# Attention projection on Trainium2: heads of four pairs moved from slots into 128 dense rows

**Profile.** One profiled execution on the slowest core, in us unless ns is written; L12 is line 12 of the kernel. 1 busy time (PEld: TensorE's weight loads), 2 busy tenths in 40 slices (PEclk: granted clock), 3 DMA queues, 4 the chain that ended last, 5 costly groups with the idle time before them and its releaser, 6 DMA issues. The chain is left out here.

```text
span 2393.2 us, 48146 instructions
## 1 busy us (share of the span) xinstructions
PE 2047.1 (86%) x17661; PEld 1737.5 (73%) x17662; DVE 1053.8 (44%) x2434; ACT 790.3 (33%) x1414; POOL 715.3 (30%) x1020
## 2 busy tenths in 40 slices
PE   6999985997696988999985999983999986699993
PEld 4777773996475986767763899972776865599993
DVE  4654545222554334645556222216564546522223
ACT  1341432443112321440431444434252241133334
POOL 3242323342101003232432344432243141334442
PEclk9999995999796998999985999995999996699997
DMA  4222207112004002212325211112323125111114
GB/s 125 47 46 46 47 20 219 32 39 63 19 0 150 18 3 41 36 32 46 55 61 176 89 39 39 38 43 70 50 49 54 22 46 172 55 40 39 39 39 135
DMA packets 64312, 142.38 MB, mean 59 GB/s; under 512 B 23957, under 2 KB 48393, under 8 KB 62888
## 3 DMA queue, kind: packets, MB, share of 16 engines
q0 software_dynamic: 36448, 75.22, 13.9%
q1 hardware_dynamic: 27720, 65.17, 9.0%
HBM read 83.92 MB, written 25.07 MB: 46 GB/s over the span
## 5 line engine op out<-in xcount | busy, mean ns | idle before, releaser
L1303 PE MATMUL pH_f<-xT_f,own_f 96*128 96x128 f32 (+3 forms) x3840 | 489.1, 284 | 2.2 <-DVE xT_f L1380 2.2
L1303 PEld LDWEIGHTS pH_f<-xT_f,own_f 96*128 96x128 f32 (+1 forms) x3840 | 472.9, 194 | 3.8 <-DVE xT_f L1380 3.8
L521 DVE TENSOR_REDUCE nm_a<-banks_a 98x2 f32<-98x392 f32 x576 | 298.7, 560 | 171.2 <-PE banks_a L670 171.0
L1313 PE MATMUL pY_f<-w,hT_f 128*128 (+1 forms) x2112 | 370.5, 326 | 3.3 <-DVE y_f L1392 2.3
L1313 PEld LDWEIGHTS pY_f<-w,hT_f 128*128 128x128 f32 (+1 forms) x2112 | 340.4, 186 | 4.5 <-issue 4.5
L466 ACT ACTIVATE pr_a<-banks_a 98x784 f32<-98x784 f32 x288 | 235.5, 819 | 278.9 <-PE banks_a L713 178.0
L1352 ACT ACTIVATE hT_f<-pH_f 128x384 f32<-128x384 f32 (+1 forms) x336 | 165.3, 492 | 477.1 <-PE pH_f L1303 477.1
L1269 POOL DMA_INDIRECT expert_rows_out<-y_f,dst x144 | 142.2, 987 | 432.0 <-DVE y_f L1392 423.2
L670 PE MATMUL banks_a<-ka_a,qa_a 48*98 48x196 f32 x2304 | 253.0, 337 | 13.3 <-DVE nm_a L521 12.2
L697 PE MATMUL banks_a<-qa_a,ka_a 49*98 49x196 f32 x2304 | 228.5, 333 | 5.2 <-ACT pr_a L466 3.9
L670 PEld LDWEIGHTS banks_a<-ka_a,qa_a 48*98 48x98 f32 x2304 | 178.1, 161 | 66.1 <-DVE nm_a L521 50.3
(11 more groups left out here) (213 smaller groups left out, 2306.3 us busy)
## 6 DMA issues: line engine op xcount, KB each, us to landing
w<-in_L_w_dram SPq DMA_DIRECT2D x6, 4608.0 KB
qa_a<-bias_a POOLq DMA_DIRECT2D x144, 98.0 KB
got_f<-expert_rows_out SPq DMA_DIRECT2D x40, 294.0 KB
qa_a<-qk_a POOLq DMA_DIRECT2D x72, 98.0 KB
ka_a<-qk_a POOLq DMA_DIRECT2D x72, 98.0 KB
expert_rows_in<-xn POOLq DMA_DIRECT2D x12, 588.0 KB, 29.4
inv_a<-inverses POOLq DMA_DIRECT2D x132, 52.1 KB, 2.1
rel<-in_L_rel_dram SPq DMA_DIRECT2D x3, 1792.0 KB
```

Source lines behind the costliest of these rows:

```text
L521: dve.tensor_reduce(nm[:, g % 2, hh, j], banks[0:T, score_bank(u, hh), 0:DUO].rearrange("p (t k) -> p t k", t=2), AX.X, ALU.max, negate=Tr ...
L1303: ins = pe.matmul(pH[:, k % 2, g, j * rows:(j + 1) * rows], own[0:kk, k % 2, kt, f:f + P], xT[0:kk, k % 2, kt], start=kt == 0, stop=kt == 1)
L1313: ins = pe.matmul(pY[:, t * C:(t + 1) * C], hT[:, k % 2, j, t * r:(t + 1) * r], w2[:, bass.ds(e * (KF * C) + j * C, C)], start=j == 0, sto ...
```

**Timings so far.**

| what | value |
|---|---|
| median of three runs | 2395.89 us |
| the profiled execution's own time | 2395.0 us |
| its span | 2393.2 us |
| mean granted TensorE clock | 0.909 |
| PE busy | 2047.1 us (86%) |
| DVE busy | 1053.8 us (44%) |
| ACT busy | 790.3 us (33%) |
| POOL busy | 715.3 us (30%) |
| projection matmuls L748, PE busy | 100.2 us in 1152 instructions |
| wait of DVE L553 (residual) for L748 | 44.2 us in 24 waits |

**Computes.**

```python
qkv = x.reshape(b, n, dim) @ qkv_w + qkv_b          # layer 0: weights transposed, LoRA on q and v
attn = einsum('bqc,bkc->bqk', q * SCALE, k) + rel_h + rel_w
attn = softmax(attn, axis=-1)
out = einsum('bqk,bkc->bqc', attn, v)               # per head, 16 channels
out = out.transpose(...).reshape(b, h, w, dim)      # 12 heads side by side: 192 channels
x = x + out @ proj_w + proj_b
```

**Patch.** Once a pair p below 4 is scaled, `gather_heads` copies it by four transfers from `oT` into a new tile `heads`, whose 128 partitions are the 8 heads of the four pairs side by side, with all images along the free axis. One matmul per bank half then projects four pairs (`project_rows`); pairs 4 and 5 are projected from slots as before, and the bias row moves to pair 4. The copies are issued by GpSimd behind the inverses of the next pair, and that of the last chunk's pair 3 by SyncE. In the last chunk the dense matmuls of the first two groups stand ahead of the wait for the last scaling.

```diff
--- before.py
+++ after.py
@@ -60,6 +60,7 @@
     return n + n % 2
 
 
+DENSE = 4
 MAX_ROWS = tiles_bound(2, E) * P
 
 
@@ -91,7 +92,7 @@
         self.eid = sb("eid", [1, MAX_ROWS // P], I32)
         self.wqk = sb("wqk", [KC, 2, 2 * C])
         self.wv = sb("wv", [KC, 2, C])
-        self.wo = sb("wo", [P, PAIRS, C])
+        self.wo = sb("wo", [P, 1 + PAIRS - DENSE, C])
         self.qkb = sb("qkb", [P, QKT])
         self.vb = sb("vb", [T, C])
         self.rel8 = sb("rel8", [P, 2, GRID, P])
@@ -302,7 +303,7 @@
         "sums_stored", "sums_in", "sums_inverted", "inverses_stored", "inverses_in", "heads_scaled"))
     s_onehot, s_ones, s_zero, s_weights = sem("onehots_set"), sem("ones_set"), sem("inverses_zeroed"), sem("keys_scaled")
     s_last, s_tail, s_stats = sem("projected"), sem("residual_added"), sem("stats_taken")
-    s_last_inv = sem("last_sums_inverted")
+    s_last_inv, s_dense, s_dense_last = sem("last_sums_inverted"), sem("heads_in_rows"), sem("last_heads_in_rows")
     s_step, s_var, s_rstd = sem("stats_step"), sem("variance"), sem("rstd")
 
     with ExitStack() as ctx:
@@ -321,6 +322,7 @@
         turned = sb("turned", [4 * GROUP, 2, T])
         pr = sb("pr", [T, PROBS, 2, DUO])
         oT = sb("oT", [P, PAIRS, CT // 2])
+        heads = sb("heads", [P, CT])
         inv = sb("inv", [P, CT // 2])
         sums = sb("sums", [T, 2 * CT // T])
         banks = ctx.enter_context(nc.psum_tensor(f"banks_a{layer}", [P, 8, 512], F32))
@@ -380,6 +382,19 @@
                         ins = put(dst[:, :, :, at:at + count], src[rows, 0:count * CHUNK * GRID].rearrange("p (w i h) -> p i h w", w=count, i=CHUNK))
                 ins.then_inc(done, 1)
 
+        def gather_heads(eng, c, p, done):
+
+            P_ = c * PAIRS + p
+            eng.wait_ge(s_scaled_o, DUOS * (P_ + 1))
+            if c and p == 0:
+                eng.wait_ge(s_side, 3 * CHUNK)
+            to = heads[:].rearrange("p (g o t) -> p o g t", o=2, t=HW)
+            for odd in range(2):
+                for hh in range(2):
+                    row = SLOT * odd + OUT_SLOT * hh
+                    at = (2 * p + hh) * HD
+                    eng.dma_start(to[at:at + HD, odd], oT[row:row + HD, p].rearrange("p (g t) -> p g t", t=HW)).then_inc(done, 16)
+
         block = ctx.enter_context(nc.Block())
 
         @block.sync
@@ -396,6 +411,7 @@
                     sp.dma_start(qa[row:row + 1, buf, at:at + GROUP * HW],
                                  chip.maxima[g].rearrange("(e r) t -> e (r t)", e=2)[hh:hh + 1]).then_inc(s_row, 16)
                 sp.wait_ge(s_row, 32 * (g + 1))
+            gather_heads(sp, NCH - 1, DENSE - 1, s_dense_last)
 
         @block.gpsimd
         def _(pool):
@@ -438,6 +454,8 @@
                 for k in range(4):
                     row = k * OUT_SLOT
                     pool.dma_start(inv[row:row + HD + 1], chip.inverses[P_, k:k + 1].broadcast_to([HD + 1, CT // 2])).then_inc(s_wide, 16)
+                if 0 < p <= DENSE and P_ != (NCH - 1) * PAIRS + DENSE:
+                    gather_heads(pool, c, p - 1, s_dense)
 
             inverse_deviation(chip, pool, var, s_var, s_rstd)
             if layer == 0:
@@ -739,14 +757,23 @@
                                         chip.wv[:, kt], start=kt == 0, stop=kt == 1)
                 ins.then_inc(s_side, 1)
 
-            def project(even, odd, g, pairs, done):
-
+            def project_rows(even, odd, g):
+
+                for k, bank in enumerate((even, odd)):
+                    for t in range(2):
+                        at = (2 * g + k) * HW + t * T
+                        pe.matmul(banks[0:T, bank, t * C:(t + 1) * C], heads[:, at:at + T], chip.wo[:, 0],
+                                  start=t == 0, stop=False, skip_group_check=True)
+
+            def project(even, odd, g, done):
+
+                pairs = range(DENSE, PAIRS)
                 for t in range(2):
                     for p in pairs:
                         for k, bank in enumerate((even, odd)):
                             r = SLOT * k
                             ins = pe.matmul(banks[0:T, bank, t * C:(t + 1) * C], oT[r:r + SLOT, p, g * HW + t * T:g * HW + (t + 1) * T],
-                                            chip.wo[r:r + SLOT, p], start=p == 0 and t == 0, stop=p == PAIRS - 1 and t == 1, skip_group_check=True)
+                                            chip.wo[r:r + SLOT, 1 + p - DENSE], start=False, stop=p == PAIRS - 1 and t == 1, skip_group_check=True)
                             if t == 1 and p == pairs[-1]:
                                 ins.then_inc(done, 1)
 
@@ -760,9 +787,16 @@
                     if s == 0 and c:
                         pe.wait_ge(s_scaled_o, c * PAIRS * DUOS)
                         pe.wait_ge(s_neg, c * NG + 2)
-                        for g in range(DUOS):
-                            pe.wait_ge(s_side_out, side(c, "o", max(0, 2 * g - 2)))
-                            project(out_bank(2 * g), out_bank(2 * g + 1), g, range(PAIRS), s_side)
+                        pe.wait_ge(s_dense, 64 * DENSE * c)
+                        pe.wait_ge(s_side_out, side(c, "o", 0))
+                        project_rows(out_bank(0), out_bank(1), 0)
+                        project_rows(out_bank(2), out_bank(3), 1)
+                        project(out_bank(0), out_bank(1), 0, s_side)
+                        project(out_bank(2), out_bank(3), 1, s_side)
+                        for g in range(2, DUOS):
+                            pe.wait_ge(s_side_out, side(c, "o", 2 * g - 2))
+                            project_rows(out_bank(2 * g), out_bank(2 * g + 1), g)
+                            project(out_bank(2 * g), out_bank(2 * g + 1), g, s_side)
                     if s + AHEAD < STEPS:
                         scores(c, s + AHEAD)
                     if s + AHEAD < CHUNK:
@@ -790,12 +824,18 @@
                         weigh(c, s - 2)
 
             pe.wait_ge(s_exp, NCH * STEPS)
+            pe.wait_ge(s_dense, 64 * (DENSE * NCH - 1))
+            pe.wait_ge(s_dense_last, 64)
+            for g in range(2):
+                project_rows(tail_banks[2 * g], tail_banks[2 * g + 1], g)
             for g in range(DUOS):
                 pe.wait_ge(s_scaled_o, (NCH * PAIRS - 1) * DUOS + g + 1)
                 if g == DUOS - 1:
                     pe.wait_ge(s_last_inv, DUOS)
                     pe.wait_ge(s_o, NCH * STEPS // 2)
-                project(tail_banks[2 * g], tail_banks[2 * g + 1], g, range(PAIRS), s_last)
+                if g >= 2:
+                    project_rows(tail_banks[2 * g], tail_banks[2 * g + 1], g)
+                project(tail_banks[2 * g], tail_banks[2 * g + 1], g, s_last)
 
 
 def route(chip, layer, experts, picks, xn, ex):
@@ -1657,8 +1697,8 @@
         a[k + "wqk"], a[k + "wv"] = halves(w[:, 0:2 * C]), halves(w[:, 2 * C:])
         wo = np.zeros((2, 2, OUT_SLOT, PAIRS, C), np.float32)
         wo[:, :, 0:HD] = o.reshape(PAIRS, 2, HD, C).transpose(1, 2, 0, 3)
-        wo[:, 0, HD, 0] = f(n + "proj_b")
-        a[k + "wo"] = wo.reshape(P, PAIRS, C)
+        wo[:, 0, HD, DENSE] = f(n + "proj_b")
+        a[k + "wo"] = np.concatenate([o[0:P, None], wo.reshape(P, PAIRS, C)[:, DENSE:]], 1)
         a[k + "qkb"] = np.ascontiguousarray(b[0:2 * C].reshape(QKT, P).T)
         a[k + "vb"] = rows(b[2 * C:], T)
```

**Predicted.** The projections were taken as bound by TensorE, and the last one's remainder after the change by VectorE. Gains of 14 us inside chunk 1 and 21 us at the end, less 12 us of waits, made 23 us: 2371 us, range 2357 to 2387.

**After the run.** New time over old: 1.0109, so slower.

The changed kernel takes 2428.84 us (median of 8 executions, 2414.59 to 2486.39) beside 2398.56 us for the kernel before (8 executions, 2394.15 to 2424.03): a ratio of 1.0109, 95% interval 1.0072 to 1.0145. It is slower by about 1%. Executions that lie over 1.5% above the shortest of their kernel (three of the eight of the changed one) stand in the medians, but not in the ratios and intervals. Its profiled execution has a span of 2427.7 us and a mean granted TensorE clock of 0.895, the kernel before 2393.2 us and 0.909. The eight executions spread more than before, and their time goes with the mean clock, 0.897 in the shortest and 0.868 in the longest.

A forecast was written before the change was run, and what follows sets the result against it.

The forecast's parts named there:

- The dense matmuls cost 0.170 us each, so TensorE saves 5.1 us a projection: In each projection, 32 dense instructions at 0.170 us (5.4 us) replace four of six pairs from slots (10.5 us).
- 4.7 us of that arrive inside chunk 1, 14 us in three layers: Projection inside chunk 1: nearly all of TensorE's saving arrives, about 4.7 us each, 14 us in three layers.
- At the end, 21 us: Attention's end: dense part of two groups fills TensorE's idle time, VectorE bounds the rest; 8, 5 and 8 us gained.
- The copies make TensorE wait 2 us for pair 5 in each chunk, 12 us: Pair 0's four copy issues on GpSimd precede pair 5's scatter: about 2 us of waiting in each of six chunks.
- the other side's list: Case against a gain: copies' small pieces delay scatters and sums, and the clock falls in new waits; about 2405 us.
- a gain at the end: At the attention's end, a little more gained if TensorE's clock no longer drops in the idle stretch; no size given.
- Later copies fall into slack of the sums' round trips: Copies after pair 0's fit into slack of the sums' round trips, the last on SyncE; no cost counted.
- The strongest way to the other side: Copies' small pieces delay scatters and sums' round trips, 6 us a chunk, more at the end; clock falls; about 2405 us.

**Why the prediction was wrong.**

It forecast about 23 us gained, 2371 us, and gave a loss of over 1% a chance of 0.04; the medians say 30 us lost, the two profiles 34.5. The step that failed is the price of the wait that the copies bring: it was put at 12 us in all, and the score loops, where it falls, took 64.6 us more.

**The main cause.** The copies of the first pair of heads (pair 0) are issued by GpSimd ahead of the transfers that bring the last pair (pair 5) into slots, called its scatter. Four issues take about 2.1 us, and TensorE then stands idle for 2.1 to 2.3 us in five of the six score loops (one a chunk, two in each of three attention layers). In three of these five the clock falls to 0.50 in the wait or up to 1.7 us behind it and stays there for 17.1 to 20.5 us, 58.1 us together. The loops hold 105.8 us at half clock in all and took 587.0 us instead of 522.4. With only the copies of pair 0 moved behind those transfers the kernel was faster than before, ratio 0.9934 (0.9897 to 0.9971); with the delay kept and TensorE given idle matmuls for its length, the loops took 540.0 us with no half clock, and the ratio was 0.9939 (0.9899 to 0.9978).

One part of the loss is not traced to that wait. The sixth loop, chunk 1 of layer 2, took 22.8 us more, with 34.1 us at half clock from its second step on, behind waits that the kernel before has too, and 10.2 us later, behind a new wait of 2.23 us for row maxima. With the copies moved it still took 12.6 us more than before. Whether the change brings its long stretch stays open.

Point by point:

- **The dense matmuls cost 0.170 us each, so TensorE saves 5.1 us a projection.** The price of a dense matmul was right: 16 take 2.84 us from first start to last end, and the next work starts 0.173 us a matmul behind the first. The saving was right only on average, and by luck: at full clock, inside chunk 1, TensorE's time fell from 15.77 to 11.59 us, by 4.2; at the end it fell by 6.1, since the kernel before had part of two of its last projections at half clock. The miss is in what two banks cost TensorE, 2.6 us by the forecast and 2.95 measured.
- **4.7 us of that arrive inside chunk 1, 14 us in three layers.** Nearly: 11.2 us, 3.7 a projection. TensorE saved 0.9 us less than forecast, as just said, and its dense matmuls for the third group of banks wait 0.45 us for VectorE to free one.
- **At the end, 21 us, because the dense part moves into idle time and VectorE bounds the rest.** Right in mechanism and sum: 20.1 us (8.5, 2.8 and 8.8 in layers 0, 2 and 3, for a forecast of 8, 5 and 8). In layer 0 VectorE is busy without a gap from its first to its last bank, 362.4 to 371.4 us. The clock that had fallen in the idle time ahead of the last projection (0.50 from 340 to 344 us in layer 0 before) does not fall there in this profile; TensorE waits 0.86 us there and not 3.31.
- **The copies make TensorE wait 2 us for pair 5 in each chunk, 12 us.** The mechanism and the wait were right: 2.25, 2.12, 2.20, 2.08 and 2.29 us, and all waits of these scores for keys sum to 12.7 us. The price was not. This is the step that failed: idle time was counted and the half clock behind it was not, and where the term had 12 us the loops measured 64.6 us. Of these, 34.5 are in the three loops whose clock fell behind the wait, 7.5 in the two that had the wait alone, and 22.8 in the sixth. With the wait filled the loops were 17.6 us over those before, so 47.0 us went with the half clock, 17 of them in the sixth loop.
- **The half clock was in the prediction, but only on the other side's list and as a gain at the end.** The rows of before held the warning: in layer 0 TensorE was idle for 3.3 us ahead of the last projection, and that ran 18.6 us instead of 15.8. The same behaviour was used for a gain and not priced for the new wait, which is shorter but stands in the middle of a stage with 87 us of TensorE work.
- **Later copies fall into slack of the sums' round trips.** Not shown, and doubtful: in loops of chunk 1 TensorE has new waits of 1.39 and 2.23 us for row maxima, while VectorE waits for the sums of the second pair. No copy of that chunk has been issued by then, and what delays those sums is open.
- **The strongest way to the other side was told as small pieces that delay the transfers behind them, with about 2405 us.** Half right: its end, half clock in the new waits, is what came; its first link is not. With copies of a single row and the projection from slots, TensorE waited 12.3 us for keys in all, beside 12.7 us with large copies.

The 6.2 us that the start of the attentions took more are no effect of the change. They are nearly all in layer 0, where VectorE's 16 normalizing instructions took 10.80 us instead of 4.72, beside GpSimd's copies of the one-hot rows; they took 10.22 us in the second profile of the kernel before, and 4.73 in the kernel with tiny copies.

A reader of the Trainium skill had a hint of the link: "TensorE: Matmul & The Clock Gate", section "HAM oscillation — how this bites in real kernels", tells of a kernel whose matmuls run at half rate again each time behind a wait for a transfer of about 3 to 5 us. The trace agrees in part: here shorter waits, of 2.1 to 2.3 us, were followed by half rate, 130 instructions where 245 fit, but only three times of five.

That the issue costs the same whatever it moves fits "DMA: Bandwidth & Descriptors", section "Anatomy of one DMA — SWDGE (gpsimd) path", of the Trainium skill, which calls the generation of descriptors small and says that many can be emitted before their cost shows. The trace agrees: one copy's issue takes 0.53 us of GpSimd with 16 rows and 0.52 us with one.

**What to carry to other kernels.**

Before work is put on an engine that issues transfers, look for the tightest deadline behind it in program order: here TensorE already waited 0.34 us for the last pair before the change (layer 0, chunk 1), and 2.1 us of issues ahead of its scatter became a wait of 2.1 to 2.3 us, while with the same issues one round trip later five of six loops took within 2.1 us of what they took before. Price a new wait of TensorE not by its length but by its length and the half clock that may follow: a wait of 2.2 us was followed by up to 20.5 us at half rate. And when a mean duration of untouched matmuls rises (337 to 360 ns and 333 to 357 ns here) with the same count, read the granted clock by stretch before any other theory.

**What the runs showed of the hardware.**

- A stretch at half clock goes on while TensorE is busy: 20.5 us with 20.09 us busy in layer 0, and 34.1 us, busy throughout, in layer 2 of the changed kernel. The first lasts nine times as long as the wait of 2.25 us in front of it.
- The same wait does not always bring it: of five waits of 2.08 to 2.29 us in one execution, three were followed by a stretch and two were not; over this and the two kernels with copies and the projection from slots, 12 of 16 such waits of 1.7 to 2.4 us were. Stretches of 3.4 to 34.1 us also began behind waits of 0.67 us in the first steps of a loop, which mostly pass without one. With the wait filled by matmuls there was none in any loop, though one other wait of 2.54 us was left.
- A transfer issued on GpSimd takes 0.53 us of that engine with 16 rows of 3136 bytes and 0.52 us with one row of 784 bytes (means of 84 copies each).
